# Mixture-of-experts stages by token: rows scattered into 256-row blocks of one expert each, in place of every expert on every token

## The diff under test

Each `ffn` becomes three stages with barriers between them (the program goes from four stages to eight).

- Route: normalize each chunk (the root by Newton steps on VectorE), transpose it and store the transpose to `xTs`, pick the two largest logits of each token, and give each of its two rows a place in blocks of 256 rows that hold one expert's tokens. GpSimd scatters the bf16 rows to those places in `xrows`, by indirect DMA of 128 rows. At the end the 39 blocks are sorted by expert, and the row numbers of their weights are worked out; a block whose expert is that of the block two before gets row numbers out of range, so that its weight load moves nothing.
- Tiles: 39 blocks in turn. Rows come by indirect DMA and are transposed on TensorE, the expert's weights come by indirect DMA into the place that the block before last used, and the results go to `yrows` in float32.
- Combine: the two shared experts on all tokens, with weights that stay in SBUF, and for each 128 tokens two gathers from `yrows`, weighted by the two gates on VectorE.

The weights are laid out by partition on the host, and `xrows` is zeroed during attention A. The attention stages keep their work; their tiles are now allocated per stage. The diff, cut to its core (it replaces the whole of `ffn`):

```diff
+def n_tiles(S):
+
+    return 2 * S // 256 + 7
...
+    w13b = nc.dram_tensor("w13b", [NEXP * 128, 2 * 8 * HID], BF16).ap()
+    w2b = nc.dram_tensor("w2b", [NEXP * 128, 4 * D], BF16).ap()
+    s13b = nc.dram_tensor("s13b", [NSH * 128, 2 * 8 * HID], BF16).ap()
+    s2b = nc.dram_tensor("s2b", [NSH * 128, 4 * D], BF16).ap()
+    xrows = nc.dram_tensor("xrows", [NTL * 256, D], BF16).ap()
+    yrows = nc.dram_tensor("yrows", [NTL * 256, D], F32).ap()
...
+                to13, to2, r = (s13b, s2b, 128 * e) if e < NSH else (w13b, w2b, 128 * (e - NSH))
+                g.dma_start(out=to13[r:r + 128, :], in_=fw13[128 * e:128 * e + 128, :]).then_inc(prestaged[e % 2], 16)
+                g.dma_start(out=to2[r:r + 128, :], in_=fw2[128 * e:128 * e + 128, :]).then_inc(prestaged[e % 2], 16)
...
+                g.dma_start(out=xrows.rearrange("(a p) d -> p a d", p=128),
+                            in_=blank[:, None, :].to_broadcast([128, 2 * NTL, D])).then_inc(st_blank, 16)
...
+        def ffn(m):
...
+                        def norm(c):
+                            cc, x = m * NCH + c, rx[c % 2]
+                            v.wait_ge(ld_rx[c % 2], 16 * (cc // 2 + 1))
+                            for j in range(NT):
...
+                                v.tensor_tensor(nw[:, 1, :], nw[:, 2, :], nw[:, 2, :], ALU.mult)
+                                v.drain()
+                                v.scalar_tensor_tensor(nw[:, 3, :], nw[:, 1, :], -0.5, nw[:, 0, :], ALU.mult, ALU.mult)
+                                v.drain()
+                                v.scalar_tensor_tensor(nw[:, 2, :], nw[:, 3, :], 1.5, nw[:, 2, :], ALU.add, ALU.mult)
+                                v.drain()
...
+                        def choose(c):
+                            b, n = fills.at["rl", m, c]
...
+                            for k, (val, out) in enumerate(((lg, f), (sc[:, 3], g))):
+                                v.tensor_reduce(top[:, 2 * k, :], val, AX.X, ALU.max)
+                                v.drain()
...
+                                    v.drain()
...
+                        def places(c):
...
+                            v.drain()
+                            v.tensor_tensor(tn[:, :, 0:NW], cnt2[:, :, None].to_broadcast([128, NEXP, NW]),
+                                            rc[:, None, 8:C256].to_broadcast([128, NEXP, NW]), ALU.is_gt)
...
+                            v.tensor_tensor(tb[:, 1], tile_no, eight(cum, NTL), ALU.is_ge)
+                            v.tensor_scalar(lim, new, 0.0, None, ALU.is_equal)
+                            v.drain()
...
+                        norm(0)
+                        for c in range(NCH):
+                            turned(c)
+                            if c:
+                                places(c - 1)
+                            if c + 1 < NCH:
+                                norm(c + 1)
+                            choose(c)
+                        places(NCH - 1)
...
+                        def send(c, j, k):
+                            at = bass.IndirectOffsetOnAxis(ap=slot[:, NT * c + j, k:k + 1], axis=0)
+                            i = g.indirect_dma_start(out=xrows[:, :], in_=rn[(m * NCH + c) % 3][:, j, :], in_offset=None,
+                                                     out_offset=at, bounds_check=far_row, oob_is_err=False)
+                            i.then_inc(sent[(m * NCH + c) % 3], 16)
+
+                        for c in range(NCH):
+                            g.wait_ge(slot_v, m * NCH + c + 1)
+                            for j in range(NT):
+                                for k in range(2):
+                                    send(c, j, k)
...
+                    p13 = [sbt(f"t_w13_{i}_", [128, 2, 8, HID], BF16) for i in range(2)]
+                    p2 = [sbt(f"t_w2_{i}_", [128, 4, D], BF16) for i in range(2)]
+                    gx = [sbt(f"t_x{i}_", [128, 2, D], BF16) for i in range(3)]
+                    gT = [sbt(f"t_T{i}_", [128, 8, 256], BF16) for i in range(2)]
...
+                        def turn(n_):
+                            t.wait_ge(ld_g[n_ % 3], 32 * use(n_ % 3, n_))
+                            for h in range(2):
+                                b, n = fills.take(("tT", m, n_, h), 6 + h)
+                                t.wait_ge(drained[b], n)
+                                for dc in range(8):
+                                    i = t.matmul(pb[h][:, 128 * dc:128 * dc + 128],
+                                                 gx[n_ % 3][:, h, 128 * dc:128 * dc + 128],
+                                                 idn_bf[:], start=True, stop=True, is_transpose=True)
+                                i.then_inc(filled[b], 1)
+
...
+                            t.wait_ge(ld_p13[n_ % 2], 16 * use2(n_))
...
-                                    b, n = fills.take(up_key(c, pos, hc, which), 2 * (hc % 2) + which)
+                                b, n = fills.take(("tu", m, n_, hc), next_bank())
+                                t.wait_ge(drained[b], n)
+                                for w in range(2):
+                                    for ic in range(8):
+                                        i = t.matmul(pf[b][:, 256 * w:256 * w + 256],
+                                                     p13[n_ % 2][:, w, ic, 128 * hc:128 * hc + 128],
+                                                     gT[n_ % 2][:, ic, :], start=(ic == 0), stop=(ic == 7),
+                                                     skip_group_check=True)
+                                i.then_inc(filled[b], 1)
+
+                        def down(n_):
+                            t.wait_ge(tgv, 4 * (c0 + n_ + 1))
+                            t.wait_ge(ld_p2[n_ % 2], 16 * use2(n_))
+                            for h in range(2):
+                                for dh in range(2):
+                                    b, n = fills.take(("td", m, n_, h, dh), next_bank())
+                                    t.wait_ge(drained[b], n)
+                                    for hc in range(4):
+                                        i = t.matmul(pf[b][:, 0:512], tH[n_ % 2][:, hc, 128 * h:128 * h + 128],
+                                                     p2[n_ % 2][:, hc, 512 * dh:512 * dh + 512],
+                                                     start=(hc == 0), stop=(hc == 3))
+                                    i.then_inc(filled[b], 1)
+
+                        turn(0)
+                        turn(1)
+                        up(0)
+                        for n_ in range(NTL):
+                            if n_ + 2 < NTL:
+                                turn(n_ + 2)
+                            if n_ + 1 < NTL:
+                                up(n_ + 1)
+                            down(n_)
+                        end_stage(t, ends + 1)
+
...
+                        def up(n_):
+                            for hc in range(4):
+                                b, n = fills.at["tu", m, n_, hc]
+                                v.wait_ge(silu_s, 4 * (c0 + n_) + hc + 1)
+                                v.tensor_tensor(tH[n_ % 2][:, hc, :], pf[b][:, 256:512], tA[hc % 2][:, :],
+                                                ALU.mult).then_inc(tgv, 1)
+                                v.drain().then_inc(drained[b], 1)
+
...
+                        def load13(n_):
+                            g.indirect_dma_start(
+                                out=p13[n_ % 2][:, :, :, :].rearrange("p a b h -> p (a b h)"), out_offset=None,
+                                in_=w13b[:, :], in_offset=bass.IndirectOffsetOnAxis(ap=widx[:, n_:n_ + 1], axis=0),
+                                bounds_check=far_w, oob_is_err=False).then_inc(ld_p13[n_ % 2], 16)
+
+                        def load2(n_):
+                            g.indirect_dma_start(
+                                out=p2[n_ % 2][:, :, :].rearrange("p a d -> p (a d)"), out_offset=None,
+                                in_=w2b[:, :], in_offset=bass.IndirectOffsetOnAxis(ap=widx[:, n_:n_ + 1], axis=0),
+                                bounds_check=far_w, oob_is_err=False).then_inc(ld_p2[n_ % 2], 16)
+
+                        def loadx(n_):
+                            for h in range(2):
+                                g.indirect_dma_start(
+                                    out=gx[n_ % 3][:, h, :], out_offset=None, in_=xrows[:, :],
+                                    in_offset=bass.IndirectOffsetOnAxis(ap=gidx[:, n_, h:h + 1], axis=0),
+                                    bounds_check=far_row, oob_is_err=False).then_inc(ld_g[n_ % 3], 16)
+
+                        def store(n_, h):
+                            at = bass.IndirectOffsetOnAxis(ap=gidx[:, n_, h:h + 1], axis=0)
+                            i = g.indirect_dma_start(out=yrows[:, :], in_=to[n_ % 2][:, h, :], in_offset=None,
+                                                     out_offset=at, bounds_check=far_row, oob_is_err=False)
```

(104 more changed lines are left out.)

794 lines of the change are left out of this document (520 added, 274 removed).

## The program it belongs to

```python
x = x + attn_a(layernorm(x))      # block-local attention with 8 global tokens
x = x + ffn(layernorm(x))
x = x + attn_b(layernorm(x))      # causal attention with a linear bias
x = x + ffn(layernorm(x))         # the same weights as the first ffn

def ffn(x):                       # x: 4096 tokens of 1024 for one core
    logits = x @ router_w + router_b                   # 8 experts
    topk_vals, topk_idx = jax.lax.top_k(logits, 2)
    gates = softmax(logits, all but the two largest at -inf)
    expert(x, w1, w3, w2) = silu(x @ w1) * (x @ w3) @ w2   # 1024 -> 512 -> 1024
    routed = sum over the 8 experts of gates[:, e] * expert(x, routed e)
    shared = sum over the 2 shared experts of expert(x, shared e)
    return routed + shared
```

## Baseline

| | before |
|---|---|
| median of 3 runs (lowest to highest) | 7865.37 us (7864.82 to 7867.45) |
| span of the profiled execution, slowest core | 7878.9 us |
| TensorE busy | 6084.2 us, 77% |
| VectorE busy | 2380.9 us, 30% |
| ScalarE busy | 1665.2 us, 21% |
| GpSimd busy | 381.0 us, 5% |
| TensorE on the chain of waits | 67% of the span |
| DMA on the chain of waits | 11% of the span |

### Its profile

The page is one execution under the profiler, slowest core; times in us unless marked ns, Lnnn a source line. Parts: engine busy times, 40 slices in busy tenths (PEclk is TensorE's granted clock), DMA queues, the critical chain, the costliest instruction groups (busy, mean ns, idle before and its releaser), DMA issues.

```text
span 7878.9 us, 95781 instructions; the slowest of 8 cores (7825.3 to 7878.9 us)
## 1 busy us (share of the span) xinstructions
PE 6084.2 (77%) x32824; PEld 2808.1 (36%) x32824; DVE 2380.9 (30%) x5754; ACT 1665.2 (21%) x2861; POOL 381.0 (5%) x702
## 2 busy tenths in 40 slices
PE   0089899878878887898557777778768987898888
PEld 0044344433333433343223333333333433343333
DVE  0033333333322332233154443332232232223222
ACT  0011111111100110011024566557720110011010
POOL 1000000000000000000000000000000000000000
PEclk9977766779999999999757777778889999999999
DMA  9800000013434344433401000000024334334433
GB/s 119 107 22 22 22 22 22 24 60 109 150 130 147 123 147 139 150 118 145 107 1 44 21 3 23 22 22 12 1 97 139 129 144 142 131 131 142 144 139 128
DMA packets 167323, 689.42 MB, mean 88 GB/s; under 512 B 14512, under 2 KB 45360, under 8 KB 125904
## 3 DMA queue, kind: packets, MB, share of 16 engines
q0 software_dynamic: 132880, 548.84, 23.1%
q1 hardware_dynamic: 33984, 134.48, 5.2%
HBM read 661.59 MB, written 98.60 MB: 96 GB/s over the span
## 4 chain that ended last, share of the span: by engine, by line
PE 67%; DMA 11%; DVE 6%; issue 5%; another core or an unknown queue 5%; ACT 4%; DVEq 1%; ACTq 0%; SPq 0%; POOLq 0%
PE pf L817 28%; PE pf L832 8%; DMA f_w2s<-ffw 7%; PE pf L287 5%; PE pf L1073 5%; ACT b_PT L1260 4%; PE pf L1089 4%; PE pf L300 3%; DMA xf<-Xa 3%; PE pf L498 1%; PE pf L441 1%; PE pb L272 1%; DVE xn L245 1%; PE pf L445 1%
## 5 line engine op out<-in xcount | busy, mean ns | idle before, releaser
L832 PE MATMUL pf<-f_w2s,f_H1G 128*128 128x512 bf16 x5120 | 1146.7, 381 | 190.6 <-DMA f_w2s<-ffw 172.0
L817 PE MATMUL pf<-xnT,f_w1s 128*128 128x512 bf16 x5120 | 1219.1, 381 | 1.9 <-DVE f_GT L922 1.9
L817 PE MATMUL pf<-xnT,f_w3s 128*128 128x512 bf16 x5120 | 1210.3, 379 | 0.0
L1260 ACT ACTIVATE b_PT<-pf,alibi_sb 128x512 bf16<-128x512 f32 (+2 forms) x1657 | 987.1, 677 | 429.7 <-PE pf L1073 250.5
L832 PEld LDWEIGHTS pf<-f_w2s,f_H1G 128*128 128x128 bf16 x5120 | 485.0, 98 | 852.3 <-issue 314.9
L1089 PE MATMUL pf<-b_Vaug,b_PT 128*128 128x65 bf16 x5565 | 495.4, 209 | 359.0 <-ACT b_PT L1260 294.9
L986 ACT ACTIVATE f_sA<-pf 128x512 bf16<-128x512 f32 x640 | 382.7, 598 | 1816.2 <-PE pf L817 1816.1
L817 PEld LDWEIGHTS pf<-xnT,f_w3s 128*128 128x128 bf16 x5120 | 501.3, 98 | 605.0 <-issue 1.6
L817 PEld LDWEIGHTS pf<-xnT,f_w1s 128*128 128x128 bf16 x5120 | 492.4, 98 | 607.3 <-issue 41.6
L1073 PE MATMUL pf<-b_QT,b_Kz 128*128 128x512 bf16 (+2 forms) x1657 | 702.0, 460 | 1.7 <-DVE b_Vaug L1207 1.3
L941 DVE SCALAR_TENSOR_TENSOR f_t<-pf,f_sA 128x512 bf16<-128x512 f32 x512 | 354.4, 692 | 1079.4 <-PE pf L817 1079.4
(11 more groups left out here) (182 smaller groups left out, 4555.5 us busy)
## 6 DMA issues: line engine op xcount, KB each, us to landing
f_w1s<-ffw POOLq DMA_DIRECT2D x160, 1024.0 KB, 6.2
f_w3s<-ffw POOLq DMA_DIRECT2D x160, 1024.0 KB, 8.3
f_w2s<-ffw POOLq DMA_DIRECT2D x320, 512.0 KB, 3.6
Xa<-xout SPq DMA_DIRECT2D x16, 2048.0 KB, 9.7
xf<-Xa SPq DMA_DIRECT2D x16, 2048.0 KB, 18.9
xf<-x SPq DMA_DIRECT2D x8, 2048.0 KB, 16.3
ffw<-f_w POOLq DMA_DIRECT2D x16, 1024.0 KB, 42.7
Xb<-xout SPq DMA_DIRECT2D x8, 2048.0 KB, 15.2
```

Source lines behind the costliest of these rows:

```text
L817: i = t.matmul(pf[b][:, 0:CH], w[:, pos % 2, ic, 128 * hc:128 * hc + 128], xnT[c % 2][:, ic, :], start=(ic == 0), stop=(ic == 7))
L832: i = t.matmul(pf[banks[j]][:, 0:512], H1G[:, e, hc, 128 * j:128 * j + 128], w2s[:, pos % 2, hc, :], start=(pos == 0 and hc == 0), stop=(p ...
L1260: s.activation(PT[u % 4][:, 0:qc], pf[b][:, 0:qc], AF.Exp, bias=alibi_sb[:, col:col + 1]).then_inc(drained[b], 1)
```

## Expected

TensorE was taken to bound the mixture stages: each would take 405 + 600 + 300 + 10 = 1315 us against 2094, saving 1560 over both, giving 6305. With 45 for unseen waits: 6350 us, between 6100 and 6700.

## On the chip

New time over old: 0.7607, so faster.

| | before | after |
|---|---|---|
| median (lowest to highest), 5 runs each | 7867.31 us (7864.82 to 7873.49) | 5976.27 us (5956.44 to 6122.51) |
| ratio to before, 95% interval | 1 | 0.7607 (0.7565 to 0.765) |
| span of the profiled execution, slowest core | 7878.9 us | 6029.7 us |
| spans of all eight cores in it | 7825.3 to 7878.9 us | 5838.7 to 6029.7 us |

The cores now differ more than before: six of them end between 5838.7 and 5869.0 us, cores 4 and 5 at 5990.6 and 6029.7.

The account below looks back on a forecast made before the run.

Parts of the forecast that it names:

- The direction and the mechanism: Mixture stages: TensorE bounds them, and the change removes six of eight routed experts' work per token; faster at 0.95.
- the tile stage: Second of the three new stages in each mixture: 39 blocks of matmuls plus stalls and filling, put at 600 us.
- Some 90 us for stalls: Tile stage: bursts of weight traffic at the eight expert changes should stall TensorE, some 90 us with filling.
- 13.0 us of TensorE per block: Tile stage: 64 half-width up matmuls, 16 down and 16 transposes make 13 us a block, 507 us for 39 blocks.
- Route, which sorts the rows: First new stage, VectorE's: 30 us per chunk, 240 in all, 300 us with first load and sorting.
- Combine: Last new stage: two shared experts, 192 matmuls per chunk at about 0.232 us, 356 us plus some 50; 405 in the sum.
- the barriers: Between the new stages of a mixture: 10 us per mixture.
- the 45 us added for unseen waits: Whole kernel: 45 us added to 6305 us for waits not seen.
- The way to the other side: GpSimd, some 360 indirect DMAs per stage: at 6 us each, tiles take 1400 us, the kernel about 8100; slower at 0.04.

## Review

### Why the prediction was wrong

**The direction and the mechanism held.** The forecast was 6350 us (6100 to 6700), faster; measured 5976 us. Each token was put through all eight routed experts though only two of them count, and taking that work from TensorE is the main cause of the 24%: TensorE was busy for 1756.6 us of a mixture (one `ffn`) before and for 824.8 us after, 932 us less out of 1005 us saved per mixture on an undisturbed core, one that does not fall behind the others. With each block's up projections done twice a tile stage grew by 271 us while TensorE's busy time grew by 273 us, so the stage is priced by its matmuls.

**The step that failed was the tile stage** (the 39 blocks of 256 rows), put at 600 us and measured at 466 us. Two terms of it were off.

- Some 90 us for stalls where the weights of the next expert arrive, and for filling. TensorE stood idle for 466.2 - 444.7 = 21 us, at the two ends of the stage; over the 400 us in its middle it was busy for 400.00. I had averaged the traffic, found it below the queue's rate, and still added stalls for bursts, without counting the lead. A place for weights comes free when a block's up projections end and is needed when those of the block after next begin: 15.5 us later, two blocks of 11.34 us less one block's up projections of 7.15. Two MB at the 319 GB/s that the queue reached take 6.6 us, the least it can be. With all weight loads after the first two blocks left out, TensorE's busy time in the stage was 444.70 us and the stage no shorter. With one place instead of two that lead falls to 4.2 us, and the stage took 531 us; at seven blocks TensorE waited 5.2 to 7.2 us for weights, so that a load was there some 10 us after its place came free, late for a lead of 4.2 us and in time for 15.5. With the weights loaded for every block it took 566 us, because the queue was full at 319 GB/s.
- 13.0 us of TensorE per block, 507 us; measured 444.7/39 = 11.4. The prices of single matmuls were means of groups whose stretches hold pauses and a granted clock of 0.94. In the tile stage TensorE was busy for 400.00 of 400 us at a granted clock of 1.00 (2.4 GHz), and there a half-width matmul cost 0.112 us and not 0.118, a transpose 0.069 and not 0.114. The transposes were the worst: before the change they ran alone, behind a wait for VectorE. The groups also overlap where one follows the other: at the new prices they add up to 463 us, and TensorE was busy for 445. The Trainium skill, "TensorE: Matmul & The Clock Gate", section "Back-to-back issue gap", gives N / 2.4 + 2.5 ns per matmul of N columns at the full clock, for a single matmul; by that 64 of 256, 16 of 512 and 16 of 128 columns come to 11.3 us, an estimate that this trace bears out with 11.34 us from block to block.

**The other stages were a little high.** Route, which sorts the rows, took 269 us and not 300, since a chunk of 512 tokens cost VectorE 27 us and not 30 (1824.86 to 1851.94 us between two of its transposes' copies). The operations that I had named make only 16 to 22 us of those 30; the rest, for the drains between them, had no price from a row. Combine took 355 us and not 405: its matmuls at 0.218 us make 335 us, and TensorE waited 2.9 us in all for VectorE's sums behind the gathers. The sum of the three over-estimates, with the barriers that these lengths contain, is 225 us per mixture, 450 us; the 45 us added for unseen waits were not there on undisturbed cores. Those end at 5840 to 5870 us.

**What I did not foresee goes the other way.** The kernel's time is that of its slowest core, and in the executions of the changed kernel at the usual clock some cores end 80 to 190 us after the quickest. By luck that brings the time nearer to the forecast: undisturbed cores alone would be 480 to 510 us under it. In the profiled one, core 5 took 610 us for its first tile stage and not 465, with gaps in TensorE's stream in each block but the last ones, in many after 52 of the 64 half-width matmuls; such a block took 13.86 us. With 491 us for the second one that is 145 + 26 us, all of the 171 us by which core 5 ended after core 0. Of the 145 us 78 are more idle time and 66 more busy time: the granted clock, still 1.00 in blocks with gaps, later fell to 0.75. The cause of the gaps is not cleared up.

Slow instruction supply through the whole block does not fit: in the run with the doubled up projections one such core ran 68 half-width matmuls without a break right after its gap, and lost about 2 us per block of 20. The weight traffic is not needed for cores to fall behind: with nearly all weight loads left out, two cores still ended at 5977.8 and 5999.5 us with an undiminished clock, and the trace of another execution shows the same gaps, milder, on a core that ended at 5891.4 us. Nor is the arrival of the rows: with row gathers that fetch nothing in most blocks a core still had gaps in nearly all of them, one of them over a stretch with a DMA share of 0.00, and a stage of 531 us. One load of instructions per gap does not fit either: during the gaps of core 5 at 2126 and 2140 us the queues that bring instructions moved nothing.

What the traces have in common is the place, just after GpSimd has issued a block's last gather, and that the last blocks, for which nothing more is gathered, have none. Undisturbed cores issue that gather at the same place, some 6 us after a block's first transpose, and have no gap. In the executions of the changed kernel at the usual clock the late cores are neighbours, 4 and 5, 6 and 7, or all of 4 to 7, and with the row gathers that mostly fetch nothing 0 and 1. That could come from something that two neighbours share, which no run varied, so the cause stays open.

**The way to the other side did not come about.** I had priced a slower kernel by GpSimd at 6 us per indirect DMA. Each held GpSimd for 1.0 us, six per block make 6 of 11.3 us, and TensorE waits for none of them after the stage's start.

### What to carry to other kernels

A kernel that computes every branch and masks the rest pays for it in the engine that bounds it; sorting rows into blocks costs here a stage of 269 us, in which VectorE is busy for 184, and 1.0 us of GpSimd per 128 rows moved, against 932 us of TensorE's time saved. Below the queue's limit, whether a transfer hides is decided by its lead (when its place comes free, when it is used) and not by the average rate: two places gave 15.5 us for a load that took some 10, one place 4.2 us. Price matmuls from a stretch that is busy throughout, not from the mean of a group with pauses in it.

### What the runs showed of the hardware

- An indirect DMA of 128 rows held GpSimd for 0.98 to 1.03 us in the median of every group (single ones for up to 2.7 us), whether its rows were 2 KB or 16 KB, and also when its row numbers were out of range: the weight loads have a median of 0.99 us, and more than half of them move nothing.
- The software queue was full at 319 GB/s (96.3% of its share) with all eight cores loading weights for every block; that is below the 350 GB/s worked out from the kernel before at a third of the share. The Trainium skill, "DMA: Bandwidth & Descriptors", section "Bandwidth", has 425 GB/s for 16 MB loaded by one DMA while the neighbouring core is idle, and about 358 for each of two neighbouring cores that load at once. No run here came to either over hundreds of us; here loads and stores of 2 to 16 KB rows are mixed, and the measurement decides.
- The row gathers and stores ran beside a TensorE at 400.00 of 400 us, so 73% of DMA share cost it nothing on an undisturbed core.
- TensorE was at a granted clock of 0.51, nearly always its lower level of 1.2 GHz, through the route stage, where it was busy for 17% of the time, and at 1.00 from 2040 to 2440 us, after the stretch of 2003 to 2040 us at 0.75 in which the blocks began.
